# Five engines' static orders: sorted by hand-set times, or placed by a list scheduler

### Which function is being tuned?

```python
q = l2norm(silu(conv4(x @ Wq))); k = l2norm(silu(conv4(x @ Wk))); v = silu(conv4(x @ Wv))
beta = sigmoid(x @ Wb) * 2.0
alpha = exp(-exp(A_log) * softplus(x @ Wa + dt_bias))
def step(state, inp):                      # 2048 steps in series
    retained = einsum('bhvk,bhk->bhv', state, k_t)
    state = a4 * (state - b4 * retained * k_t) + b4 * v_t * k_t
    return state, einsum('bhvk,bhk->bhv', state, q_t)
out = rms(out) * o_norm_w * silu(x @ Wg)
x = layernorm(x + out @ Wo)
x = layernorm(x + mlp(x))
```

### What does the change do?

The steps and their hand-set times stay. The filler steps go. `arrange` builds from `before` (what a step waits for on each engine) and WORK (how long it takes there) a graph of tasks, and places them one by one on a time line of the five engines: among all ready tasks the one that can start first, and among equals the one with the lowest cost. The cost is the hand-set time with LATER, less URGENT; a task of ScalarE that needs another function table costs 2 more. Steps of the same name keep their order. The order in which the tasks were placed on an engine is that engine's program. The residual add (`mix` on VectorE) gets one more wait, on the final step of the tile before. The diff, cut to its core:

```diff
-FILL_CHUNK = (0.3, 0.6, 1.5, 4.3, 4.6, 5.2, 10.5, 11.5, 12.5, 13.5)
-FILL_TAIL = 24
+URGENT = {"solve": 30.0, "state": 30.0, "read": 30.0, "gpq": 30.0, "decay": 10.0, "scores": 10.0, "logs": 10.0, "cneg": 10.0,
+          "norm2": 5.0, "units": 10.0, "turn": 10.0, "cross1": 10.0, "cross2": 10.0, "blocks": 30.0, "block": 30.0,
+          "invert": 10.0}
+SWITCH = 2.0
@@ order
-    n = 0
-    for c in range(CPB * batches - 8, CPB * batches):
-        for at in FILL_CHUNK:
-            put(PHASE * c + at, "fill", n, 0)
-            n += 1
-    for k in range(FILL_TAIL):
-        put(end + k * 28.0 / FILL_TAIL, "fill", n + k, 0)
     return out
@@
-def program(steps, engine):
-
-    return [st[1:] for st in sorted(steps, key=lambda st: st[0] + LATER.get(st[1], {}).get(engine, 0.0))]
+WORK = {
+    "begin": (("pe", 1.37),),
+    "proj": (("pe", 1.37), ("act", 0.65), ("pool", 1.1)),
...
+    "solve": (("pe", 0.66), ("act", 0.3)),
+    "state": (("pe", 1.08), ("dve", 0.45)),
+    "read": (("pool", 0.65), ("pe", 0.66), ("dve", 0.6)),
...
+}
+LOAD = 1.28
+LANDING = {"scores": 2.2, "units": 4.0, "blocks": 3.2, "block": 2.4, "rms": 2.2}
...
+FIRST = 26.0
+WEIGHTS = 66.0
+HOP = 0.15
+def before(step, engine, earlier):
...
+    elif at == ("solve", "pe"):
+        need("dve", "read", s, i)
+        of_tile("act", "cross2", chunk // 2)
+    elif at == ("solve", "act"):
+        of_chunk("pe", "outs", chunk - 1)
...
+def arrange(steps):
...
+    while left:
+        best = None
+        for engine in ENGINES:
+            hold = 0.0
+            if engine == "pe" and len(ring) >= 3:
+                hold = done_at.get((EVACUATE[ring[-3][0]], ring[-3]), 1e9)
+            for step, at in ready[engine].items():
+                t = max(at, free[engine])
+                if engine == "pe" and step[0] in EVACUATE:
+                    t = max(t, hold)
+                cost = urge[engine][step]
+                if engine == "act" and TABLE.get(step[0], table) != table:
+                    cost += SWITCH
+                if best is None or (t, cost) < best[0]:
+                    best = ((t, cost), engine, step)
+        (t, _), engine, step = best
...
+        end = t + length(engine, step, table)
...
+        free[engine] = end
+        orders[engine].append((t, step))
+        land = end + (LANDING.get(step[0], 0.0) if engine == "sp" else 0.0)
+        done_at[engine, step] = land + HOP
...
+def program(orders, engine):
+
+    return [step for _, step in orders[engine]]
@@ post_ln_block
-    steps = order(NG)
+    steps = arrange(order(NG))
@@ mix on VectorE
+                if tile >= 1:
+                    dve.wait_ge(fin_done, tile)
@@ TensorE
-            def fill(n):
-
-                if n == 0:
-                    pe.wait_ge(silu_done, NSTEP * (NT // TPB))
-                for k in range(4):
-                    mm(proj_bank[n % 2][:, 0:BT], w_taps[:, 0, 0, k, :], x16[:, 0, k:BT + k], start=(k == 0), stop=(k == 3))
```

More of the change, by code:

```diff
@@ L213, in order @@
     finish(end + 2, groups - 1, TPG - 1)
-    n = 0
-    for c in range(CPB * batches - 8, CPB * batches):
-        for at in FILL_CHUNK:
-            put(PHASE * c + at, "fill", n, 0)
-            n += 1
-    for k in range(FILL_TAIL):
-        put(end + k * 28.0 / FILL_TAIL, "fill", n + k, 0)
-    return out
-def program(steps, engine):
-    return [st[1:] for st in sorted(steps, key=lambda st: st[0] + LATER.get(st[1], {}).get(engine, 0.0))]
+    return out
+WORK = {
+    "begin": (("pe", 1.37),),
+    "proj": (("pe", 1.37), ("act", 0.65), ("pool", 1.1)),
+    "norm2": (("pe", 1.1),),
+    "logs": (("pe", 0.0), ("dve", 0.2), ("act", 0.7)),
+    "cneg": (("dve", 0.2),),
+    "cum": (("pool", 0.9), ("pe", 0.8), ("act", 0.6), ("dve", 0.3)),
+    "decay": (("pool", 2.1), ("pe", 0.5), ("dve", 0.7), ("act", 0.8)),
+    "scores": (("pe", 1.1), ("dve", 0.85), ("sp", 1.9)),
+    "units": (("sp", 2.4),),
+    "invert": (("dve", 0.52),),
+    "blocks": (("sp", 3.9),),
+    "block": (("sp", 1.9),),
+    "turn": (("dve", 0.9),),
+    "cross1": (("pe", 0.7), ("act", 0.75)),
+    "cross2": (("pe", 0.7), ("act", 0.75)),
+    "keys": (("pe", 0.6), ("dve", 0.7)),
+    "vals": (("pe", 0.65), ("dve", 0.7)),
+    "gate": (("pe", 0.85), ("act", 0.65), ("pool", 1.3)),
+    "solve": (("pe", 0.66), ("act", 0.3)),
+    "state": (("pe", 1.08), ("dve", 0.45)),
+    "read": (("pool", 0.65), ("pe", 0.66), ("dve", 0.6)),
+    "readq": (("pe", 0.66),),
+    "gpq": (("dve", 0.3),),
+    "outs": (("pe", 0.66),),
+    "o": (("dve", 0.3),),
+    "rms": (("sp", 0.45), ("dve", 1.3)),
+    "gated": (("act", 0.55), ("dve", 0.9)),
+    "turn_o": (("pe", 0.4), ("act", 0.4)),
+    "mix": (("pe", 0.7), ("dve", 0.8)),
+    "ln1": (("act", 0.55), ("dve", 0.35)),
+    "split": (("pe", 0.27), ("act", 0.3), ("dve", 0.3)),
+    "up": (("pe", 0.6), ("act", 0.62), ("dve", 0.7)),
+    "mid": (("pe", 1.9), ("act", 0.62), ("dve", 0.7)),
+    "down": (("pe", 0.6), ("dve", 0.85)),
+    "ln2": (("act", 0.55), ("dve", 0.35), ("sp", 0.45)),
+}
@@ new lines @@
+APART = {("decay", "pool"), ("read", "pool"), ("rms", "sp")}
+TABLE = {"proj": "silu", "gate": "silu", "logs": "exp", "cum": "exp", "decay": "exp", "gated": "exp", "ln1": "exp",
+         "ln2": "exp"}
+LOAD = 1.28
+LANDING = {"scores": 2.2, "units": 4.0, "blocks": 3.2, "block": 2.4, "rms": 2.2}
+EVACUATE = {"gate": "act", "vals": "dve", "decay": "dve", "scores": "dve", "keys": "dve", "cross1": "act",
+            "cross2": "act", "turn_o": "act", "mix": "dve", "split": "dve", "up": "dve", "mid": "dve", "down": "dve"}
@@ new lines, with need, of_tile, of_chunk @@
+ENGINES = ("pe", "dve", "act", "pool", "sp")
+FIRST = 26.0
+WEIGHTS = 66.0
+HOP = 0.15
+def before(step, engine, earlier):
+    name, s, i = step
+    chunk = CPG * s + i
+    tile = TPG * s + i
+    out = []
+    def need(eng, name, s, i):
+        if s >= 0 and i >= 0:
+            out.append((eng, (name, s, i)))
+    def of_tile(eng, name, t):
+        if t >= 0:
+            need(eng, name, t // TPG, t % TPG)
+    def of_chunk(eng, name, c):
+        if c >= 0:
+            need(eng, name, c // CPG, c % CPG)
+    at = (name, engine)
+    if name in ("begin", "proj", "norm2", "logs") and step in earlier:
+        for eng, other in earlier[step].get(engine, ()):
+            need(eng, *other)
+    if at == ("proj", "act"):
+        of_chunk("pe", "readq", CPB * (s + 1) - RING - 1)
+        if i == NSTEP - 1:
+            need("pe", "vals", s - 2, 0)
+    elif at == ("norm2", "pe"):
+        need("pool", "proj", s, 2 * i)
+        need("pool", "proj", s, 2 * i + 1)
+    elif at == ("logs", "act"):
+        need("dve", "vals", s - 2, 0)
+        of_tile("dve", "rms", TPB * (s - 4) + 1)
+    elif at == ("cneg", "dve"):
+        need("act", "logs", s, 0)
+        need("dve", "cum", 0, 0)
+        of_tile("pool", "decay", TPB * (s - 2) + 1)
+    elif at == ("decay", "pool"):
+        need("dve", "cneg", tile // TPB, 0)
+        of_tile("dve", "decay", tile - 1)
+        of_tile("act", "decay", tile - 2)
+        of_chunk("dve", "scores", 2 * (tile - 2) + 1)
+    elif at == ("decay", "pe"):
+        need("pool", "decay", s, i)
+    elif at == ("scores", "pe"):
+        need("pe", "logs", chunk // CPB, 0)
+    elif at == ("scores", "dve"):
+        tile = chunk // 2
+        of_tile("act", "decay", tile)
+        if tile >= TPG:
+            of_chunk("sp", "scores", 2 * (tile - TPG) + 1)
+        of_tile("pe", "cross1", tile - TPG)
+        of_chunk("pe", "outs", 2 * (tile - SLOTS) + 1)
+    elif at == ("scores", "sp"):
+        need("dve", "scores", s, i - 1)
+    elif at == ("units", "sp"):
+        of_chunk("sp", "scores", 2 * (TPB * s + i) + 1)
+        need("sp", "blocks", s - 1, 0)
+    elif at == ("invert", "dve"):
+        need("dve", "invert", s, i - 1) if i > 1 else None
+        if i == 1:
+            need("sp", "units", s, 0)
+            need("sp", "units", s, 1)
+    elif at == ("blocks", "sp"):
+        need("dve", "invert", s, B - 2)
+        of_tile("sp", "block", TPB * (s - 2) + 1)
+    elif at == ("block", "sp"):
+        need("sp", "blocks", tile // TPB, 0)
+        need("pool", "cum", 0, 0)
+        of_chunk("pe", "solve", 2 * (tile - TPG) + 1)
+    elif at == ("turn", "dve"):
+        need("sp", "block", s, i)
+        of_tile("act", "cross1", tile - 1)
+    elif at == ("cross1", "pe"):
+        need("dve", "turn", s, i)
+    elif at == ("cross1", "act"):
+        of_tile("pe", "cross2", tile - 1)
+    elif at == ("cross2", "pe"):
+        need("act", "cross1", s, i)
+    elif at == ("keys", "pe"):
+        need("pe", "logs", chunk // CPB, 0)
+    elif at == ("keys", "dve"):
+        of_tile("act", "decay", chunk // 2)
+        of_chunk("pe", "state", 2 * (chunk // 2 - 2) + 1)
+    elif at == ("vals", "pe"):
+        need("act", "proj", s, NSTEP - 1)
+    elif at == ("vals", "dve"):
+        need("act", "logs", s, 0)
+        of_chunk("dve", "read", CPB * (s - 1) - 1)
+    elif at == ("gate", "act"):
```

(177 more changed lines are left out.)

### Where does the old version spend its time?

How to read it: one execution, slowest core, us unless ns; L and a number is a source line. 1 busy time by engine, 2 the same in 40 slices (tenths; PEclk the granted TensorE clock), 3 DMA queues, 4 the chain that set the end, 5 groups by cost and what they waited for, 6 DMA issues and landing times.

```text
span 668.1 us, 21611 instructions
## 1 busy us (share of the span) xinstructions
PE 583.3 (87%) x9190; PEld 492.4 (74%) x9190; DVE 394.6 (59%) x1153; ACT 312.0 (47%) x538; POOL 152.1 (23%) x169
## 2 busy tenths in 40 slices
PE   4689899939898989898889989998999679989997
PEld 3567688837787878777778867876788567778886
DVE  0798127815854695457655764668457855754442
ACT  3344533423365655456255545647365534335343
POOL 1077723401141223021412041213121301001000
PEclk9999799968999999999899979999999998899999
DMA  5820020040023002300130013100310131020000
GB/s 170 240 54 1 2 56 11 8 78 18 2 36 71 2 10 33 73 2 10 21 67 22 11 18 55 37 1 20 62 35 3 21 61 34 10 33 11 10 6 8
DMA packets 83024, 23.77 MB, mean 36 GB/s; under 512 B 72048, under 2 KB 79472, under 8 KB 82928
## 3 DMA queue, kind: packets, MB, share of 16 engines
q1 hardware_dynamic: 82928, 22.40, 15.7%
HBM read 17.14 MB, written 5.24 MB: 33 GB/s over the span
## 4 chain that ended last, share of the span: by engine, by line
PE 56%; DVE 24%; issue 9%; ACT 5%; SPq 2%; POOL 2%; DMA 1%; DVEq 0%; ACTq 0%; POOLq 0%
PE bank L1233 16%; PE bank L1258 5%; DVE prod L1022 5%; PE bank L1423 4%; PE bank L1268 4%; PE recur_ps L1371 3%; DVE xinv L1025 3%; PE bank L1303 3%; PE recur_ps L1359 2%; DVE dec L922 2%; PE bank L1304 2%; DVE h L1148 2%; PE bank L1330 2%; PE bank L1294 2%; PE recur_ps L1381 1%
## 5 line engine op out<-in xcount | busy, mean ns | idle before, releaser
L1233 PE MATMUL bank<-x,w_taps 128*128 128x256 f16 x1728 | 218.7, 280 | 9.4 <-DVE w_taps L930 5.9
L1233 PEld LDWEIGHTS bank<-x,w_taps 128*128 128x128 f16 x1728 | 164.3, 100 | 39.9 <-issue 7.7
L646 POOL TENSOR_TENSOR sq<-kq 128x512 f32<-128x512 f32 x64 | 68.4, 1070 | 321.7 <-ACT kq L745 303.9
L1025 DVE TENSOR_TENSOR xinv<-xinv,prod 128x30 f32<-128x30 f32 (+7 forms) x240 | 76.5, 319 | 8.3
L1022 DVE TENSOR_TENSOR prod<-xinv,unit 128x30 f32<-128x30 f32 (+7 forms) x240 | 70.8, 295 | 3.4
L745 ACT ACTIVATE kq<-bank 128x512 f32<-128x512 f32 x64 | 37.9, 595 | 57.5 <-PE bank L1233 57.2
L1258 PE MATMUL bank<-x,w_taps 128*128 128x256 f16 x416 | 55.3, 282 | 0.0
L745 ACT ACT_TABLE_LOAD x38 | 48.8, 1283 | 0.7
L1258 PEld LDWEIGHTS bank<-x,w_taps 128*128 128x128 f16 x416 | 39.1, 100 | 6.5
L1303 PE MATMUL bank<-kq 128*64 128x64 f32 x512 | 35.1, 233 | 8.7 <-DVE h L1148 8.7
L1001 DVE SCALAR_TENSOR_TENSOR nmat<-bank,dec 128x256 f32<-128x256 f32 x32 | 13.6, 424 | 48.0 <-PE bank L1304 44.7
(11 more groups left out here) (150 smaller groups left out, 933.3 us busy)
## 6 DMA issues: line engine op xcount, KB each, us to landing
unit<-scratch SPq DMA_DIRECT2D x32, 128.0 KB, 2.8
kq<-in_L_attn_conv_k SPq DMA_DIRECT2D x8, 256.0 KB, 10.1
kq<-in_L_attn_conv_q SPq DMA_DIRECT2D x8, 256.0 KB, 10.1
scratch<-nmat SPq DMA_DIRECT2D x64, 32.0 KB, 1.7
xinv<-scratch SPq DMA_DIRECT2D x32, 64.0 KB, 2.4
scratch<-xinv SPq DMA_DIRECT2D x32, 64.0 KB, 2.7
umat<-scratch SPq DMA_DIRECT2D x64, 32.0 KB, 2.0
nmat<-in_L_attn_x SPq DMA_DIRECT2D x4, 256.0 KB, 3.9
```

What stands on the lines that cost most here:

```text
L646: nc.gpsimd.tensor_tensor(sq[:, pos % 2, :].rearrange("p (n t) -> p n t", t=2 * C), src, src, ALU.mult).then_inc(sq_done, 1)
L1025: vec.tensor_tensor(xinv[:, 0:rows, i + 1:B], xinv[:, 0:rows, i + 1:B], cut, ALU.add).then_inc(inv_step, 1)
L1233: last = mm(proj_bank[proj_use[b, pos] % 2][:, slot * BT:(slot + 1) * BT], w_taps[:, 2 * pos + slot, w_part, j, :], x16[:, x_part, b * BT ...
```

### What were the times without the change?

| | |
|---|---|
| median of 3 runs | 671.23 us (670.61 to 674.0) |
| the profiled execution, its own time | 670.13 us |
| its span in the trace | 668.1 us |
| mean granted TensorE clock | 0.962 |
| TensorE busy | 583.3 us (87% of the span) |
| VectorE busy | 394.6 us (59%) |
| ScalarE busy | 312.0 us (47%) |
| GpSimd busy | 152.1 us (23%) |
| first recurrence matmuls | between 150 and 165 us |
| ScalarE table loads in the costliest group | 38, 48.8 us |

### Faster or slower?

Change in run time: -4.3%.

The changed kernel took 642.49 us (median of 4 runs, 639.05 to 647.33) against 670.92 us before: a ratio of 0.9574, 95% interval 0.9491 to 0.9656, so 4.3% faster. Medians and ranges are over all executions of a kernel, ratios leave out those that the chip ran in its slower state. The same kernel timed again beside later experiments took 641.09 us, ratio 0.9548 (0.9504 to 0.9592). The profiled execution took 645.48 us with a span of 643.8 us. Its mean granted TensorE clock is 0.889; before it was 0.962.

What follows compares the result with a forecast made beforehand. The prediction took TensorE to bound the kernel from 30 us on. From 668 us it took off 125 us around the real work and added back 30 and 40 us of idle time: 613, stated as 615 us, range 590 to 650.

Steps and rivals of the forecast that it cites:

- raster: Hand order's 15 us spacing of recurrence steps; without it, later batches' projections and relations were to fill the middle.
- the real work of 513 us: TensorE's busy time after 30 us without the filler matmuls, whose results nobody reads; forecast as 513 us.
- 70 us of idle time: TensorE idle time expected to remain after 30 us: 40 us in the middle plus 30 us at the end.
- The case held against the forecast: Without filler the clock falls in the thin end and the middle gains nothing: about 685 us; chance of slower 0.07.
- the middle: From 30 to 495 us: in-order engines following modelled durations still lose about 8% of 465 us, near 40 us.
- the thin end: Behind 495 us: 97 us of TensorE work without filler in 173 us; 30 us were to stay idle.
- The path of the last batch: Decay, scores, inversion, two DRAM trips, four serial chunks and last tile: some 100 us, about 70 us TensorE work.

### Why was the prediction right in direction and half off in size?

The forecast was 615 us in a range of 590 to 650; the kernel took 642.49 us. A gain of 56 us was forecast and 28 us came.

**The main cause of the gain is the placement.** With the hand-timed orders kept and only the filler taken out, the kernel took 680.7 us, 1.6% more than before (ratio 1.0159, interval 1.0079 to 1.0239). So all of the 4.3% comes from the order of the steps: from that kernel to the changed one it is 38 us. The prediction named this cause: steps that no longer wait for their turn in a raster fill TensorE's idle time. Between 30 and 495 us that idle time fell from 49 to 25 us, the last batch's projections ended 23 us earlier, and the last inversion, packed into 18.7 us instead of 31.0, ended 41 us earlier (550.3 against 591.0 us).

**The step that failed is the real work of 513 us, which the clock stretched.** The prediction added 30 us of start, 513 us of real TensorE work and 70 us of idle time, and let the work stay what it had been at the clock of before. The span splits the same way into 30 us, 541.5 us of work (556.5 less 15.0) and 72.3 us of idle time. The idle time came out within 3 us, by luck as the next paragraphs show; the work was 28.5 us too small. The matmuls that are left are the same, but from 495 us on they ran at a granted clock of 0.68 instead of 0.96, with whole stretches at 0.50, which is the lower level of 1.2 GHz. The lines of the MLP's 512 by 512 layer show the price: the mean of its matmuls (the last number before the second bar, in ns) over the whole changed kernel, and of those behind 570 us; in the kernel before the mean was 219 ns:

```profile
L1751 PE MATMUL bank<-h,w 128*128 128x128 f16 x512 | 38.7, 246 | 3.6 <-DVE h L1483 3.6
```

```profile
L1751 PE MATMUL bank<-h,w 128*128 128x128 f16 x128 | 13.6, 303 | 3.1 <-DVE h L1483 3.1
```

A group of 32 of them took 1.96 us at 516 us, where the clock was 1.00, and 3.59 to 3.60 us at 558, 581 and 602 us. In the Trainium skill, "TensorE: Matmul & The Clock Gate", section "What's actually happening", the clock is said to be set by how busy the engine has been, half speed after idling and full speed after sustained work. The trace agrees on the way down: TensorE stood idle for 5.5 us until 538.66 us, the clock read 1.00 before and 0.50 behind that wait, and 16 of the recurrence's matmuls took 1.06 us where they took 0.66 at 515 us. On the way up it does not agree by the busy time of the profile: from 570 to 605 us TensorE was busy 31.8 of 35 us, and the clock stayed at 0.50.

**The case held against the forecast was the one that half came true.** The prediction named the falling clock only as the strongest way to a slower kernel, at 685 us with a chance of 7%, and joined to a middle that gains nothing. The two came apart: the middle gained and the clock fell. The clock belonged into the sum. The hand order without its filler is what came near the 685 us, at 680.7. What the clock was worth in the changed kernel was then measured: with filler put back into the gaps of the placed order, the kernel took 631.9 us (ratio 0.9422, interval 0.9354 to 0.9489, against 0.9548, 0.9504 to 0.9592), the clock behind 495 us was 0.97, and the way from the end of the last inversion to the last result took 72.6 us and not 91.1. That is some 10 us of the 27 by which the forecast missed. The trace of that kernel shows why it isn't more: it splits into 14.7 us in the first 30, 519.3 us of real work behind them (574.2 busy, less 14.7 and less 40.2 of filler) and 78.9 us filled or idle, where I had 513 and 70. So with the clock held up the work is nearly the 513 us, and the gaps are 9 us larger than forecast: part of what the low clock added to the matmuls ran in time that would have been spent waiting. Which waits these are, no run says.

**Two terms of idle time were each off and made up for one another.** For the middle, 30 to 495 us, I had 8% or 40 us, and it was 25 us. For the thin end behind it I had 30 us, and it was 47. The path of the last batch was put at some 100 us with 70 us of TensorE work in it; from its last projection to the end it is 147 us in the changed kernel, 129 us even with filler in the gaps, and before it was 149. The marks of the kernel before could have been read for it.

**What was not priced, since no row shows it: taking the recurrence first.** With an empty urgency table the placed kernel took 636.0 us (ratio 0.9373, interval 0.9294 to 0.9451), and with filler as well 627.1 us (0.9294, 0.9239 to 0.9348). The urgency is no part of the gain. It seems to cost something: 0.8% by the medians, and by the ratios 1.3% with filler and 1.8% without, which rests on two executions. How it would cost is open. One effect of the table is seen: a 12 us wait of TensorE at 540 us, where `gpq`, which is urgent, stands behind `o`, which is not, and `o` behind 20 rows of the inversion. But taking those steps ahead by hand left the time as it was (644.4 us, ratio 0.9585): a new wait of 5.5 us opened at the MLP, the inversion took 2.4 us longer, the clock stayed low, and the first chunk that needs the inversion came less than 1 us earlier. Which engine's new order carries how much of the placement's gain wasn't tried.

### What carries over to other kernels?

Taking work out of the way is priced at the clock that the engine will have afterwards: where the thinned part leaves the engine idle, as here for 5.5 and then 12 us in one piece, price its matmuls at both levels, and put that into the sum, not into the counter-case. A list scheduler knows its own gaps, and filler can go there: here it gave back 10 us when it went only into these. That it held nothing up is not shown, as the real gaps are not quite those of the model. An urgency table has to be closed under "waits for", or an urgent step stands behind a step that isn't urgent; and it should be compared with an empty one, which here was no slower and probably faster.

### What did the runs show of the hardware?

Once down, the clock came back only for moments although TensorE looked busy: in the changed kernel it read 1.00 from 562 to 565 us, then 0.50 from 570 to 605 us and 0.84 from 605 to 610. Stretches of 15 us, in the changed kernel and then in the same kernel with filler matmuls in its gaps (the busy times of each engine, then the clock):

```profile
525.00:540.00 15.00, 9.13 (x180) 7.95 (x177) 12.97 (x45) 6.49 (x12) 2.00 (x3) 0.82 0.17 38
540.00:555.00 15.00, 2.90 (x26) 2.87 (x26) 11.53 (x45) 0.05 (x1) 0.44 (x1) 0.50 0.13 20
555.00:570.00 15.00, 11.60 (x155) 10.33 (x155) 8.29 (x23) 6.17 (x12) 0.18 (x1) 0.61 0.13 22
570.00:585.00 15.00, 12.94 (x203) 11.84 (x199) 3.12 (x9) 5.61 (x13) 0.61 (x1) 0.50 0.02 5
585.00:600.00 15.00, 13.88 (x164) 12.37 (x161) 8.06 (x24) 6.85 (x14) 1.37 (x2) 0.50 0.04 11
```

```profile
540.00:555.00 15.00, 11.87 (x118) 10.18 (x116) 13.24 (x54) 0.28 (x1) 0.00 (x0) 1.00 0.02 3
555.00:570.00 15.00, 14.73 (x191) 13.33 (x192) 8.57 (x22) 5.57 (x11) 0.61 (x1) 0.77 0.24 41
570.00:585.00 15.00, 14.06 (x300) 12.15 (x298) 7.33 (x21) 9.49 (x20) 1.23 (x2) 1.00 0.03 7
585.00:600.00 15.00, 13.87 (x243) 12.06 (x242) 10.03 (x30) 7.82 (x17) 0.73 (x1) 1.00 0.04 11
```

The clock fell in the first wait, ahead of the 12 us one. From the timeline of the changed kernel:

```profile
532.48 0.66 PE L1676 MATMUL recur_ps<-state,kq 128*64 128x32 f32 x16
538.66 1.06 PE L1687 MATMUL recur_ps<-rhs,umat 64*64 64x32 f32 x16 [5.52 <-DVE rhs L1394]
```

From 585 to 600 us the busy time is 13.88 and 13.87 us, and the clock 0.50 and 1.00. A slowed matmul fills the time that it takes, so the busy share does not tell the two levels apart; the granted clock has to be read beside it. What TensorE did before differs: in the changed kernel it had stood idle for 5.5 and for 12 us, and with filler the emptiest of these stretches had 11.87 us busy. But that does not settle it, since with filler the clock also read 0.50 for a while, from 560 to 563 us with TensorE busy throughout, and came back. What brings the clock down and up in these stretches stays open.
